# Probabilities scaled on GpSimd by a per-partition scalar operand instead of a broadcast tensor operand

## The chip, the cores and the metric

The kernel runs as one program on all 8 cores of one Trainium2 chip, each with its own rows of the input. The metric is device microseconds of the slowest core. TensorE is PE (its weight loads are PEld), VectorE is DVE, ScalarE is ACT, GpSimd is POOL and SyncE is SP.

## The reference

The layer is an attention block with low-rank queries and keys, followed by a feed-forward block with a low-rank side path, each modulated by shift, scale and gate vectors:

```python
h = _layernorm(x) * (1 + ca) + sa
q = (rmsnorm(h @ w_qa, g_qa) @ w_qb)                   # 32 heads, 128 plain + 64 rotary columns
k_c, k_rope = rmsnorm(kv[..., :64], g_kva), kv[..., 64:]   # kv = h @ w_kva
scores = einsum('bhqd,bhkd->bhqk', query, key_s) * scaling
attn = softmax(scores, axis=-1)
out = einsum('bhqk,bhkd->bhqd', attn, v)
x = x + ga * (out.transpose(0, 2, 1, 3).reshape(b, s, NH * VD) @ w_o)
h = _layernorm(x) * (1 + cb) + sb
x = x + gb * (h @ W.T + bias + lora(h))
```

The batch is 2, a sequence has 512 tokens, the hidden size is 512, and all of it is fp32. The part that matters here is the softmax: each row of exponentials is multiplied by the reciprocal of its sum.

## The kernel before

Each core owns 128 query tokens of one batch row and computes the 512 keys of that row itself. After an opening (modulation, layer norm, latents of queries and keys, up to about 30 us) comes a loop of 32 slots, one head each, in groups of four heads, and then a close (second layer norm and feed-forward). Products that need more precision than fp32r are split in a high and a low part, so most tiles come as `_hi` and `_lo`: ACT writes the high part, and DVE (from PSUM) or POOL (from SBUF) subtracts it from the value for the low part.

The path of head i through the engines is as follows. PE writes `scores` in a PSUM bank (L521, L524, L527). DVE takes the row maximum (`neg_max`, L904). ACT takes the exponential into the SBUF ring `probs` of six buffers and its row sum (L1141). DVE takes the reciprocal `row_rec`, one number per partition (L874). The row is then scaled by it in place. POOL does that for 25 of the 32 heads (L1265, in the slot after the exponential), and DVE for the other 7, every fourth one from slot 7 (L877). Three slots after its scores PE turns the scaled rows (`turn_probs`, L537), ACT and DVE split them in `pt_hi` and `pt_lo` (L1121, L883), and per group PE multiplies them with the key latents (L551), then with the value weights (L565), and projects (`project`, L581 to L583).

Around this each engine has other work in an order that is written out by hand; there is no scheduler, and each engine runs its list strictly in order, waiting on semaphores:

- POOL, in slot i: the scaling of head i-1, then `rope_low` for a group of query weights that is to come (L1207, L1211) where one is due, then `wo_low` of output weights (L1251), from slot 20 on also `wo_low_last` (L1258). Behind the loop it has three more `wo_low` and a few products for the close.
- DVE, in slot i: the reciprocal for head i-1, the maximum of head i, rotary products of the next group (L789 to L793), `pt_lo`, `v_lo` (L889), and pieces of the modulation sums: `sum_chunk` (L716 for the first chunk, L717 for the three others, which read two SBUF tensors, `wm` and `mod_sum`), and the gates (L855, L858, L862).
- PE waits for DVE's rotary products before it turns the queries (L434), and for DVE's `v_lo` before the first `project` of a group (L581).
- SP issues the loads. Those of query weights wait for POOL's L1211, and those of output weights for POOL's L1251.

The lines that the change touches, in POOL's loop over the slots:

```python
n = i - 1
if n >= 0 and not on_vector(n):
    pool.wait_ge(rec_ready, n + 1)
    gp.tensor_tensor(probs[:, n % PROBS, :], probs[:, n % PROBS, :],
                     row_rec[:, n % PROBS:n % PROBS + 1].broadcast_to((P, S)),
                     ALU.mult).then_inc(normed, 1)
```

Of the kernel before, what the change touches and what calls it, by code (L numbers as in the profile page):

```python
# [9 lines left out]
B, S, H = 2, 512, 512  # L10
NH = 32
QR, KVR, RD, ND, VD = 192, 64, 64, 128, 128
P = 128
# [21 lines left out]
PROBS = 6  # L35
# [19 lines left out]
def build(nc, x, x_others, cond, small, w_lat, wq_pack, rope_pack, wv_pack, wo_pack, w_mod, w_mod_a,  # L55
# [8 lines left out]
    with ctx:  # L64
        def sb(name, shape, dt=fp32, where=ctx):
            return where.enter_context(nc.sbuf_tensor(name, shape, dt))
# [69 lines left out]
        row_rec = sb("row_rec", [P, PROBS])  # L136
# [26 lines left out]
        probs = sb("probs", [P, PROBS, S])  # L163
# [56 lines left out]
        def slots():  # L220

            return range(NH)
# [30 lines left out]
        def on_vector(i):  # L253

            return i >= WO_LAG and i % GH == GH - 1
# [107 lines left out]
        def _(pe):  # L363
# [37 lines left out]
            def query(g, half=0):  # L401

                _, heads, cols, bank = query_part(g, half)
                if g > 0:
                    pe.wait_ge(w_hi_ready, 2 * g)
                    pe.wait_ge(w_lo_ready, 2 * g)
                else:
                    pe.wait_ge(first_hi, 2 * half + 1)
                    pe.wait_ge(first_lo, 2 * half + 1)
                pe.wait_ge(rope_hi_ready, g + 1)  # L410
                pe.wait_ge(rope_lo_ready, 2 * (g + 1))
                if g == 0:
                    pe.wait_ge(qlat_hi, 2)
                    pe.wait_ge(qlat_lo, 2)
                else:

                    pe.wait_ge(q_lo_ready, queries_by(g - 1) if g > 1 else 1)
                hi_a = wh[:, g % W_RING, 0, heads].rearrange("p h d -> p (h d)")
                lo_a = wl[:, g % W_RING, heads].rearrange("p h d -> p (h d)")
                hi_lo_b = wh[:, g % W_RING, 1, heads].rearrange("p h d -> p (h d)")  # L420
                mm(bank[:, cols], qa_lo[:, :], hi_a, start=True, stop=False)
                mm(bank[:, cols], qa_hi[:, :], lo_a, start=False, stop=False)
                mm(bank[:, cols], qa_hi[:, :], hi_a, start=False, stop=False)
                if g == 0:
                    pe.wait_ge(first_hi, 2 * half + 2)
                    pe.wait_ge(first_lo, 2 * half + 2)
                mm(bank[:, cols], qb_lo[:, :], hi_lo_b, start=False, stop=False)
                mm(bank[:, cols], qb_hi[:, :], hi_lo_b, start=False, stop=True).then_inc(q_done, 1)

            def turn_query(g, half=0):  # L430
                count, heads, _, bank = query_part(g, half)
                pe.wait_ge(q_roped, count)
                for h in range(heads.start, heads.stop):
                    last = turn(bank[:, h * P:(h + 1) * P], qs[:, h, :], ident[:, :])  # L434
                last.then_inc(qt_done, 1)
# [258 lines left out]
        def _(dve):  # L694
# [100 lines left out]
            def query_low(g, half=0):  # L795
                count, _, cols, bank = query_part(g, half)
                dve.wait_ge(q_hi_ready, count)
                v.tensor_tensor(q_lo[:, g % 2, cols], bank[:, cols], q_hi[:, g % 2, cols].bitcast(fp32),
                                ALU.subtract).then_inc(q_lo_ready, 1)
# [389 lines left out]
        def _(pool):  # L1189
            gp = nc.gpsimd  # L1190
# [12 lines left out]
            def rope_low(g):  # L1203

                pool.wait_ge(rope_hi_ready, g + 1)
                raw = rope_in[:, g % RAW_WQ]
                gp.tensor_tensor(wl[:, g % W_RING, :, KVR:P], raw[:, 0], wh[:, g % W_RING, 0, :, KVR:P].bitcast(fp32),  # L1207
                                 ALU.subtract).then_inc(rope_lo_ready, 1)

                pool.wait_ge(rope_lo_ready, 2 * g + 1)  # L1210
                gp.tensor_tensor(wh[QRB:P, g % W_RING, 1, :, KVR:P], raw[QRB:P, 1],  # L1211
                                 wh[QRB:P, g % W_RING, 1, :, KVR:P].bitcast(fp32), ALU.subtract).then_inc(rope_lo_ready, 1)
                pool.wait_ge(rope_lo_ready, 2 * g + 2)
# [35 lines left out]
            def wo_low(m):  # L1249
                pool.wait_ge(wo_hi_ready, m + 1)  # L1250
                gp.tensor_tensor(wo_lo[:, m % WO_RING, :], wo_in[:, m // GH % 2, m % GH, :],  # L1251
                                 wo_hi[:, m % WO_RING, :].bitcast(fp32), ALU.subtract).then_inc(wo_lo_ready, 1)

            def wo_low_last(h):
                pool.wait_ge(wo_hi_last_ready, h + 1)
                pool.wait_ge(q_done, queries_by(G - 1))
                hi, lo = wo_split(NH - GH + h)
                gp.tensor_tensor(lo, wo_last[:, h, :], hi.bitcast(fp32), ALU.subtract).then_inc(wo_lo_last_ready, 1)  # L1258

            for i in slots():  # L1260
                g, r = divmod(i, GH)
                n = i - 1
                if n >= 0 and not on_vector(n):
                    pool.wait_ge(rec_ready, n + 1)
                    gp.tensor_tensor(probs[:, n % PROBS, :], probs[:, n % PROBS, :],  # L1265
                                     row_rec[:, n % PROBS:n % PROBS + 1].broadcast_to((P, S)),
                                     ALU.mult).then_inc(normed, 1)
                if i + 1 in (2, 3):
                    rope_low(i + 1)
                if i >= WO_LAG:  # L1270
                    wo_low(i - WO_LAG)
                if i - 1 in ABSORBED_IN:
                    rope_low(ABSORBED_IN[i - 1])
                if i in LOW_AT:
                    wo_low_last(LOW_AT.index(i))
# [90 lines left out]
```

## Time and profile before

| | us |
|---|---|
| time, median of 3 runs (lowest to highest) | 151.01 (150.68 to 151.52) |
| span of the profiled execution, slowest core (core 4) | 149.1 |
| spans of the 8 cores | 147.7 to 149.1 |
| PE busy | 135.2 (91%) |
| DVE busy | 121.4 (81%) |
| ACT busy | 100.1 (67%) |
| POOL busy | 89.8 (60%), of which the 25 scalings 26.5 |

The span goes from the first to the last instruction of the profiled core; the time of a run also holds what lies around it, here 1.9 us. Busy shares are averages over an opening, the loop and a close with different limits. The granted TensorE clock is 1.00 of full speed (the upper level, 2.4 GHz) in all stretches.

### The profile page before, as it was taken

The numbers are of one execution on the slowest core, as the hardware profiler recorded it, in microseconds if no ns is written. First come the engines' busy times: TensorE is split into PE (matmuls) and PEld (weight loads), VectorE is DVE, ScalarE is ACT, GpSimd is POOL, SyncE is SP. The second block draws the span as 40 slices with busy tenths as digits, with TensorE's granted clock in tenths as the row PEclk, the third lists the DMA queues.
The fourth block names the chain that finished last, engine by engine and source line by source line (L and its number), as shares of the span: only waits on it lengthen the run. The fifth ranks groups of instructions, "written<-read, shape, count | busy, mean of one in ns | idle before, by whom it ended". The sixth has DMA issues, their size and how long they took to land.

```text
span 149.1 us, 2615 instructions; the slowest of 8 cores (147.7 to 149.1 us)
## 1 busy us (share of the span) xinstructions
PE 135.2 (91%) x833; PEld 114.0 (76%) x833; DVE 121.4 (81%) x268; ACT 100.1 (67%) x230; POOL 89.8 (60%) x94
## 2 busy tenths in 40 slices
PE   0499988999988998999999999999999979999993
PEld 0298877888776676888788877888878858879993
DVE  0489757958999999999997998999999887777612
ACT  3425586977976598696867759786899587751300
POOL 1000079556856687666658756667798899993300
PEclk9999999999999999999999999999999999999999
DMA  4999997498999981474779207935993910000002
GB/s 107 205 288 322 332 339 243 149 228 274 275 313 323 320 296 41 97 253 43 232 202 338 112 8 144 347 134 169 257 348 101 353 49 0 0 2 0 0 4 70
DMA packets 10526, 27.28 MB, mean 183 GB/s; under 512 B 1552, under 2 KB 2320, under 8 KB 9360
## 3 DMA queue, kind: packets, MB, share of 16 engines
q1 hardware_dynamic: 10080, 26.32, 57.8%
q10 hardware_dynamic: 432, 0.79, 2.3%
q8 instruction: 7, 0.11, 0.3%
q14 instruction: 7, 0.06, 0.1%
HBM read 26.84 MB, written 0.26 MB: 182 GB/s over the span
## 4 chain that ended last, share of the span: by engine, by line
PE 38%; DVE 31%; ACT 11%; issue 8%; DMA 7%; SPq 4%; ACTq 0%; DVEq 0%
DMA wm_a<-in_w_mod_a 7%; DVE neg_max L904 6%; PE ps L551 5%; DVE mod_sum L717 4%; DVE pt_lo L883 3%; PE ps L537 3%; PE ps L581 3%; SPq L325 3%; PE ps L687 2%; PE ps L583 2%; PE ps L582 2%; ACT pt_hi L1121 2%; ACT probs L1141 2%; PE ps L521 2%; PE ps L565 2%
## 5 line engine op out<-in xcount | busy, mean ns | idle before, releaser
L1251 POOL TENSOR_TENSOR wo_lo<-wo_in,wo_hi 128x512 fp32r<-128x512 f32 x28 | 37.2, 1332 | 7.6 <-ACT wo_hi L1096 7.6
L1265 POOL TENSOR_TENSOR probs<-probs,row_rec 128x512 f32<-128x512 f32 x25 | 26.5, 1059 | 19.2 <-DVE row_rec L874 18.9
L1141 ACT ACTIVATE probs<-ps,neg_max 128x512 f32<-128x512 f32 x32 | 22.1, 690 | 12.5 <-DVE neg_max L904 12.5
L883 DVE TENSOR_TENSOR pt_lo<-ps,pt_hi 128x512 fp32r<-128x512 f32 x32 | 21.9, 684 | 2.5 <-ACT pt_hi L1121 2.2
L904 DVE TENSOR_REDUCE neg_max<-ps 128x1 f32<-128x512 f32 x32 | 21.6, 676 | 2.5 <-PE ps L527 2.5
L1121 ACT ACTIVATE pt_hi<-ps 128x512 fp32r<-128x512 f32 x32 | 19.2, 599 | 5.9 <-PE ps L537 5.6
L537 PEld LDWEIGHTS ps<-ident,probs 128*128 128x128 f32 x128 | 15.9, 140 | 4.3
L537 PE MATMUL ps<-ident,probs 128*128 128x128 f32 x128 | 19.1, 272 | 0.0
L1096 ACT ACTIVATE wo_hi<-wo_in 128x512 fp32r<-128x512 f32 x28 | 17.8, 634 | 0.2 <-DMA wo_in<-in_wo_pack 0.2
L581 PE MATMUL ps<-wo_hi,v_lo 128*128 128x512 f32 x28 | 12.3, 438 | 2.3 <-issue 1.3
L521 PE MATMUL ps<-kt_hi,q_hi 128*128 128x512 f32 x32 | 14.2, 445 | 0.1
L717 DVE SCALAR_TENSOR_TENSOR mod_sum<-wm,s_col,mod_sum 128x512 f32<-128x512 f32 x12 | 12.6, 1051 | 0.3
L524 PE MATMUL ps<-kt_hi,q_lo 128*128 128x512 f32 x32 | 12.7, 398 | 0.0
L527 PE MATMUL ps<-kt_lo,q_hi 128*128 128x512 f32 x32 | 12.6, 393 | 0.0
L1232 POOL CAST wh<-rope_in 128x512 fp32r<-128x512 f32 x2 | 1.2, 610 | 18.0 <-DMA rope_in<-in_rope_pack 18.0
L583 PE MATMUL ps<-wo_hi,v_hi 128*128 128x512 f32 x28 | 11.1, 395 | 0.0
L582 PE MATMUL ps<-wo_lo,v_hi 128*128 128x512 f32 x28 | 11.0, 393 | 0.0
L551 PE MATMUL ps<-pt_lo,kc 128*128 128x512 f32 x32 | 9.3, 414 | 0.6 <-DVE pt_lo L883 0.6
L551 PE MATMUL ps<-pt_hi,kc 128*128 128x512 f32 x32 | 8.9, 399 | 0.0
L565 PE MATMUL ps<-x_sb,wv_in 128*128 128x128 f32 x64 | 8.5, 276 | 0.0
L383 PEld LDWEIGHTS ps<-wq_in 128*128 128x128 f32 x64 | 8.1, 191 | 0.4
L383 PE MATMUL ps<-wq_in 128*128 128x64 f32 x64 | 8.2, 269 | 0.0
(170 smaller groups left out, 323.5 us busy)
## 6 DMA issues: line engine op xcount, KB each, us to landing
wo_in<-in_wo_pack SPq DMA_DIRECT2D x7, 1024.0 KB, 8.1
wq_in<-in_wq_pack SPq DMA_DIRECT2D x8, 512.0 KB, 10.8
wm<-in_w_mod SPq DMA_DIRECT2D x16, 256.0 KB, 6.7
wm_a<-in_w_mod_a SPq DMA_DIRECT2D x8, 256.0 KB, 10.1
rope_in<-in_rope_pack SPq DMA_DIRECT2D x8, 256.0 KB, 9.9
wv_in<-in_wv_pack SPq DMA_DIRECT2D x8, 256.0 KB, 4.2
wo_last<-in_wo_pack SPq DMA_DIRECT2D x1, 1024.0 KB, 8.0
w_ffn_sb<-in_w_ffn SPq DMA_DIRECT2D x1, 1024.0 KB, 10.9
```

The costliest lines, as they stand in the source:

```text
L521: mm(bank[:, :], q_hi[:, g % 2, cols], kt_hi[:, :], start=True, stop=False)
L537: last = turn(t_bank[i % 2][:, j * P:(j + 1) * P], probs[:, i % PROBS, j * P:(j + 1) * P], ident[:, :])
L551: last = mm(pv_bank[:, :], kc[:, j, :], part[:, g % 2, j].rearrange("p h q -> p (h q)"), start=(part is pt_hi and j == 0), stop=(part is p ...
L581: mm(o_bank[:, :], lo[:, cols], w_hi, start=(m == 0), stop=False)
L717: return v.scalar_tensor_tensor(total, rows, s_col[:, k:k + 1], total, ALU.mult, ALU.add)
L883: v.tensor_tensor(pt_lo[:, g % 2, :, h, :], t_bank[i % 2][:, :].rearrange("p (j q) -> p j q", q=P), pt_hi[:, g % 2, :, h, :].bitcast(fp32) ...
L904: v.reduce_max(neg_max[:, i % PROBS:i % PROBS + 1], s_bank[i % 2][:, :], AX_X, negate=True).then_inc(max_ready, 1)
L1096: a.activation(wo_hi[:, m % WO_RING, :], wo_in[:, m // GH % 2, m % GH, :], ACT.Copy).then_inc(wo_hi_ready, 1)
L1121: a.activation(pt_hi[:, g % 2, :, h, :], t_bank[i % 2][:, :].rearrange("p (j q) -> p j q", q=P), ACT.Copy).then_inc(t_hi_ready, 1)
L1141: a.activation(probs[:, i % PROBS, :], s_bank[i % 2][:, :], ACT.Exp, bias=neg_max[:, i % PROBS:i % PROBS + 1], accum_out=row_sum[:, i % PR ...
L1251: gp.tensor_tensor(wo_lo[:, m % WO_RING, :], wo_in[:, m // GH % 2, m % GH, :], wo_hi[:, m % WO_RING, :].bitcast(fp32), ALU.subtract).then_ ...
L1265: gp.tensor_tensor(probs[:, n % PROBS, :], probs[:, n % PROBS, :], row_rec[:, n % PROBS:n % PROBS + 1].broadcast_to((P, S)), ALU.mult).the ...
```

## The change

The scaling on POOL becomes an instruction that reads one tensor, `probs`, and takes `row_rec` as a scalar operand with one value per partition. Before, it read two tensors, the second of which was `row_rec` repeated 512 times along the row. The values computed, the buffers, the waits and the signals stay as they were. All instructions of all engines stay in their order; on POOL 25 instructions change their kind.

```diff
                 if n >= 0 and not on_vector(n):
                     pool.wait_ge(rec_ready, n + 1)
-                    gp.tensor_tensor(probs[:, n % PROBS, :], probs[:, n % PROBS, :],
-                                     row_rec[:, n % PROBS:n % PROBS + 1].broadcast_to((P, S)),
+                    gp.tensor_scalar(probs[:, n % PROBS, :], probs[:, n % PROBS, :], row_rec[:, n % PROBS:n % PROBS + 1], None,
                                      ALU.mult).then_inc(normed, 1)
```

## Rows read from the trace of the kernel before

**Rows 1.** The page's parts 1 and 4: busy us (share); the chain by engine.
```profile
PE 135.2 (91%) x833; PEld 114.0 (76%) x833; DVE 121.4 (81%) x268; ACT 100.1 (67%) x230; POOL 89.8 (60%) x94
...
PE 38%; DVE 31%; ACT 11%; issue 8%; DMA 7%; SPq 4%; ACTq 0%; DVEq 0%
```

**Rows 2.** Stretches: us, busy us (instructions) of PE, PEld, DVE, ACT, POOL; clock, DMA.
```profile
72.00:106.00 34.00, 34.00 (x193) 28.38 (x192) 32.40 (x63) 25.79 (x58) 22.96 (x21) 1.00 0.63 189
30.00:58.00 28.00, 26.00 (x160) 20.67 (x159) 25.14 (x58) 21.05 (x53) 18.55 (x20) 1.00 0.90 273
```

**Rows 3.** Line L1265 alone: ns min/median/max; below, who waited for it (nobody).
```profile
L1265 POOL TENSOR_TENSOR probs<-probs,row_rec x25: 1032/1041/1486, 31.0 to 124.6; 128x512 f32<-128x512 f32 x25
...
who waited for it (us, times):
```

**Rows 4.** POOL by line and form: busy us, mean ns | idle before, releaser.
```profile
L1232 POOL CAST wh<-rope_in 128x512 fp32r<-128x512 f32 x2 | 1.2, 610 | 18.0 <-DMA rope_in<-in_rope_pack 18.0
...
L1245 POOL CAST kc<-kp 128x256 fp32r<-128x256 f32 x1 | 0.4, 401 | 0.1
L1201 POOL TENSOR_SCALAR_AFFINE_SELECT ident<-ones 128x128 f32<-128x128 f32 x1 | 0.3, 292 | 0.1
...
L1199 POOL MEMSET eps_ln<- 128x1 f32 x1 | 0.1, 98 | 0.0
```

**Rows 5.** Timeline of POOL, 39 to 49 us: start, us taken [idle before <-releaser].
```profile
39.44 1.04 POOL L1265 TENSOR_TENSOR probs<-probs,row_rec 128x512 f32<-128x512 f32 x1 [0.56 <-DVE row_rec L874]
...
41.25 0.73 POOL L1211 TENSOR_TENSOR wh<-rope_in,wh 64x256 fp32r<-64x256 f32 x1
...
45.92 1.04 POOL L1265 TENSOR_TENSOR probs<-probs,row_rec 128x512 f32<-128x512 f32 x1 [2.14 <-DVE row_rec L874]
...
47.73 0.73 POOL L1211 TENSOR_TENSOR wh<-rope_in,wh 64x256 fp32r<-64x256 f32 x1
```

**Rows 6.** Timeline of DVE, 39 to 49 us, line L717 alone.
```profile
41.37 1.16 DVE L717 SCALAR_TENSOR_TENSOR mod_sum<-wm,s_col,mod_sum 128x512 f32<-128x512 f32 x1
...
45.03 0.74 DVE L717 SCALAR_TENSOR_TENSOR mod_sum<-wm,s_col,mod_sum 128x512 f32<-128x512 f32 x1
...
47.85 1.16 DVE L717 SCALAR_TENSOR_TENSOR mod_sum<-wm,s_col,mod_sum 128x512 f32<-128x512 f32 x1
```

**Rows 7.** Timeline of PE, 43 to 58 us: two of its waits.
```profile
44.57 0.66 PE L434 MATMUL ps<-ident,qs 128*128 128x128 f32 x4 [0.56 <-DVE qs L793]
...
57.22 0.47 PE L581 MATMUL ps<-wo_hi,v_lo 128*128 128x512 f32 x1 [0.58 <-issue]
```

**Rows 8.** Timeline of POOL, DVE and PE, 57 to 72 us.
```profile
61.34 1.28 POOL L1251 TENSOR_TENSOR wo_lo<-wo_in,wo_hi 128x512 fp32r<-128x512 f32 x1
...
61.97 2.05 DVE L717 SCALAR_TENSOR_TENSOR mod_sum<-wm,s_col,mod_sum 128x512 f32<-128x512 f32 x2
...
66.63 1.29 DVE L717 SCALAR_TENSOR_TENSOR mod_sum<-wm,s_col,mod_sum 128x512 f32<-128x512 f32 x1
66.64 0.74 POOL L1211 TENSOR_TENSOR wh<-rope_in,wh 64x256 fp32r<-64x256 f32 x1
...
70.43 0.68 DVE L889 TENSOR_TENSOR v_lo<-ps,v_hi 128x512 fp32r<-128x512 f32 x1
...
71.21 0.47 PE L581 MATMUL ps<-wo_hi,v_lo 128*128 128x512 f32 x1 [0.43 <-issue]
```

**Rows 9.** Timeline of ACT, DVE and POOL, 109 to 112 us.
```profile
109.49 0.66 ACT L1096 ACTIVATE wo_hi<-wo_in 128x512 fp32r<-128x512 f32 x1
...
110.31 0.87 DVE L717 SCALAR_TENSOR_TENSOR mod_sum<-wm,s_col,mod_sum 128x512 f32<-128x512 f32 x1
...
110.58 1.76 POOL L1251 TENSOR_TENSOR wo_lo<-wo_in,wo_hi 128x512 fp32r<-128x512 f32 x1
```

**Rows 10.** Timeline of POOL and PE behind the loop: last `wo_low` and last `project`.
```profile
128.25 4.24 POOL L1251 TENSOR_TENSOR wo_lo<-wo_in,wo_hi 128x512 fp32r<-128x512 f32 x3
...
133.80 0.40 PE L581 MATMUL ps<-wo_hi,v_lo 128*128 128x512 f32 x1
```

## The prediction

> **What bounds the kernel now.** I read the page's busy shares and its chain of waits first. PE is busy 135.2 of 149.1 us, and the chain that ended last runs 38% through PE and 31% through DVE; no step of POOL stands in it, with 60% busy [rows 1]. So POOL bounds nothing by itself. The view of the changed line says the same from the other side: nobody waited for it [rows 3]. That is no accident of one slot, since PE turns the rows of a head three slots after its scores, and POOL scales them one slot after the exponential. A shorter scaling therefore pays nothing directly.
>
> Next come the stretches. From 72 to 106 us PE is busy 34.00 of 34.00 us, whatever the others do. From 30 to 58 us it is busy 26.00 of 28.00, while DVE has 25.14 us of work there [rows 2]. In the early loop PE has 2.0 us of holes, and the holes have DVE's name on them: 0.56 us at 44.57 for the rotary products, and 0.58 us at 57.22 ahead of the first projection, which needs `v_lo` from DVE [rows 7]. A third, 0.43 us at 71.21, stands ahead of the same projection of the next group [rows 8]. What can shorten the kernel is DVE being earlier at these three places.
>
> The timelines of POOL and DVE, laid side by side, show how POOL gets into that. Line L717 reads two SBUF tensors. At 45.03 POOL is idle, and the instruction takes 0.74 us. At 41.37 and at 47.85 it takes 1.16 us [rows 6]: each time POOL had begun an L1211 a tenth of a us earlier, at 41.25 and 47.73, and held it for 0.73 us [rows 5]. The end of L717 is POOL's end plus 0.55 us both times (41.98 and 42.53; 48.46 and 49.01). So DVE stands still until POOL's instruction is over. In both places POOL's list is a scaling and two instructions of `rope_low`, back to back: 1.04 and twice 0.73 us fill the 2.54 us from 39.44 to 41.98 [rows 5]. When the scaling is shorter, the L1211 behind it ends earlier, and L717 too. That is the way in which this change can reach the end.
>
> **The new instruction's cost.** No row shows a tensor-by-scalar instruction on POOL. From below, the nearest row is the cast of the same 128x512 elements, which reads one tensor and writes one: 0.610 us [rows 4]. Half as many take 0.401 us, so a column costs 0.82 ns, and 128 columns would take 0.297 us by that line; the affine select, one tensor in with arithmetic on it, takes 0.292 us for 128 columns [rows 4]. So arithmetic of that sort costs nothing visible beside reading and writing. A second access for 128 scalars I price as the shortest instruction that POOL has, the 128x1 memset, 0.098 us [rows 4]; it may also cost nothing. From above, the nearest row is the instruction it replaces, 1.041 us in the median [rows 3], and the next a product of two full tensors, 1.28 us [rows 8]. I take 0.61 + 0.10 = 0.71 us, since one tensor is read and not two: each of the 25 scalings becomes 0.33 us shorter, 8.3 us of POOL's 89.8 in all. The bounds for the range are 0.61 (0.43 us shorter) and 1.28 (0.24 us longer).
>
> The Trainium skill ("GPSIMD Engine Reference", section 3.1) gives 769 ns for 512 elements of a tight one-input loop, where the cast's row shows 610. By 0.77 us the saving would be 0.27 us an instruction and the sum below 0.97 us in place of 1.09, which is the same forecast within a tenth.
>
> **What of it reaches the end.** I go from place to place.
>
> First place, 39 to 58 us. The scaling at 39.44 ends 0.33 us earlier, so do the two instructions of `rope_low`, and L717 ends at 42.20 in place of 42.53. The reciprocal, the maximum and the rotary products stand behind it on DVE without a gap, and PE's hole of 0.56 us at 44.57 shrinks by 0.33. At 45.92 the scaling waited for a reciprocal (idle 2.14 us, [rows 5]), which itself now comes 0.33 earlier; with its own 0.33 the L1211 ends at 47.80 in place of 48.46. L717 asks for its turn at 47.52 and still waits, until 47.80, so it ends at 48.35 in place of 49.01: 0.66 us. PE's hole at 57.22 is 0.58 us, and with what is left of the holes ahead of it there is room for 0.66. Term: 0.66 us.
>
> Second place, 60 to 71 us. PE has no hole there until 71.21. `wo_low` at 61.34 follows a scaling without a gap, and the first of the two L717 at 61.97 waits for it: two of them take 2.05 us where two times 0.74 is 1.48 [rows 8]. This wait shrinks by 0.33. The L717 at 66.63 then asks at 66.30, and that decides more than 0.33: in the trace it came 0.01 us before the L1211 of 66.64 and yet stood until its end (1.29 us against 0.74). Coming at 66.30, it has only the end of the instruction ahead of L1211 before it. `v_lo`, at 70.43 [rows 8] with DVE busy all the way, comes at least 0.43 us earlier, and the hole at 71.21, 0.43 us, closes. Term: 0.43 us, and no more, as the hole has no more.
>
> Rest of the loop. Between 72 and 106 us I count nothing, however much DVE wins: PE is full [rows 2], and that is the cover under which the waits behind `wo_low` go. From 106 us on I count nothing either, since gains and losses can both occur there (first rival). The close is not touched: POOL's three `wo_low` run until 132.49, and PE takes the last of them with L581 at 133.80 [rows 10]; being earlier with them frees nothing.
>
> SP's queue: loads wait for L1211 and L1251, and these come earlier by up to 0.66 us. Nothing stands in the chain for that but DMA of the opening, so it is priced at zero; if it were not, it would be a gain.
>
> Sum: 0.66 + 0.43 = 1.09 us. The sum is made in an execution with a span of 149.1 us, which becomes 148.0; the time around it, 1.9 us up to the median of 151.01, stays. Forecast: 151.01 - 1.09 = 149.9 us.
>
> **Rivals.** First, the gain is given back at another place. The L717 at 110.31 starts 0.27 us before the `wo_low` at 110.58, takes 0.87 us nearly undisturbed, and it is POOL that waits (1.76 against 1.28 us). This `wo_low` can begin when ACT's `wo_hi` is there, at 109.49 + 0.66 = 110.15 [rows 9]. With a scaling 0.33 us shorter ahead of it POOL is ready at 110.25, before DVE; then DVE waits until 110.25 + 1.28 = 111.53, ends 0.55 later, and loses about 0.9 us against 111.18, in a part of the loop that ends with a wait of PE for DVE and ACT. It decides from 0.27 us of shortening on, or not at all if DVE too is earlier there. In full it gives 151.01 - 1.09 + 0.9 = 150.8; with the second place failing as well, 151.2. Against it speaks that PE has been full up to 106, so that DVE may come in with the same lead as POOL. The Trainium skill ("SBUF — State Buffer", section "Who interferes with whom") puts it as a rule that the order of issue decides which of the two engines blocks, not the shape of the operation. This trace bears it out in both directions: 1.16 us of DVE at 41.37, 1.76 us of POOL at 110.58.
>
> Second, slower than before: the new instruction takes longer than the old one. Where each scaling takes as long as POOL's product of two full tensors, 1.28 us, it is 0.24 us longer, and the places above go the other way: L1211 and so L717 end 0.24 and 0.48 us later by 49 us (PE's holes grow, nothing covers it), and 0.24 at the second place, where the hole grows too: 151.01 + 0.72 = 151.7 us. At 1.5 us it would be 0.46 x 3 = 1.4, or 152.4. It decides from 1.041 us on. For it speaks only that no row shows the instruction, and that a GpSimd instruction's time is that of its program; against it speak both rows with one input.
>
> Third, the new instruction takes the time of the old, because the old one already reads its second operand from one place (1.041 against 1.28 us, so it has some of the advantage): 151.0 us.
>
> **How the numbers follow.** Forecast 149.9 with 0.53; first rival, 150.8 to 151.2, with 0.24; second, 151.7 to 152.4, with 0.16; third with 0.07. The forecast's own range: below, 0.61 us an instruction gives 0.86 + 0.43 = 1.29, and if the rest of the loop also passes on one shift of 0.43 at each of its two ends, 2.15 and 148.9; above, 150.4, if the second place gives nothing (0.66 alone). The range goes from 148.9 to 152.0: it takes in the first and third rival and the second up to about 1.37 us an instruction, and leaves out some 5 in 100 below and 10 above. A difference of 0.5%, 0.75 us, is about what a measurement of this kernel can tell from none. Faster than 150.25: the forecast, less a few hundredths for its upper end, 0.51. Within: the first and third rival and that end, 0.32. Slower: the second, 0.17.
>
> **What would show it.** In the profile after: the group of L1265 at 0.6 to 0.8 us, x25, POOL's busy time at about 81.5; L717 near 42 and 48 us ending earlier by a third of a us and by two thirds; the hole ahead of L581 at about 70 us gone; PE still full from 72 to 106. The first rival shows as a long L717 near 110 us and a `wo_low` of 1.28 beside it. The forecast is wrong if L1265 lies above 1.04, or if L717 keeps its waits although L1265 is short; then what holds DVE is not what I think.

## The result: slower by 4.2%, and the profile after

| | before | after |
|---|---|---|
| time, median of 4 runs (lowest to highest), us | 151.19 (150.68 to 151.52) | 157.44 (157.02 to 157.92) |
| ratio, 95% interval | | 1.0416 (1.0384 to 1.0448) |
| spans of the 8 cores in the profiled execution, us | 147.7 to 149.1 | 153.2 to 155.8 |

The change costs 6.25 us where 1.09 us of gain was forecast. One run each of e4, e7, e9 and e10 below was slow, with a lower clock on some cores (157.36, 164.86, 159.71 and 163.19 us), and stands in no time or ratio here. The page of the kernel after, on its slowest core (core 2), has in parts 1, 4 and 5:

```profile
PE 138.8 (89%) x833; PEld 116.0 (74%) x833; DVE 123.6 (79%) x268; ACT 100.3 (64%) x230; POOL 104.2 (67%) x94
...
DVE 39%; PE 35%; POOL 12%; issue 8%; DMA 2%; ACT 2%; DVEq 0%
...
L1265 POOL TENSOR_SCALAR probs<-probs,row_rec 128x512 f32<-128x512 f32 x25 | 39.1, 1566 | 14.7 <-DVE row_rec L874 14.3
```

The view of the changed line alone, same kernel (ns lowest/median/highest, then who waited for it):

```profile
L1265 POOL TENSOR_SCALAR probs<-probs,row_rec x25: 1556/1565/1575, 30.9 to 129.7; 128x512 f32<-128x512 f32 x25
who waited for it (us, times):
  PEld ps L537: 2.8, 2
  PE ps L537: 2.0, 2
```

The new instruction takes 1.566 us, against 1.041 in [rows 3]. It is not a third shorter but half as long again: 25 times 0.525 us are 13.1 us, and POOL's busy time went from 89.8 [rows 1] to 104.2. POOL stands in the chain with 12%, where it had no step, and PE now waits for the line that nobody waited for.

Where the time went is told best by the list of PE's idle stretches. From here on all timelines are of core 4, the slowest before (span 149.1 us, after 154.8), so that like stands beside like. Its opening took 0.33 us more in this execution (start of the row maximum of head 3: 37.62 before, 37.95 after), which is taken off below. Before, these are PE's idle stretches in the loop beside the three in [rows 7] and [rows 8]:

```profile
47.99 1.21 PE L551 MATMUL ps<-pt_lo,kc 128*128 128x512 f32 x4 [0.60 <-DVE pt_lo L883]
...
55.98 0.66 PE L434 MATMUL ps<-ident,qs 128*128 128x128 f32 x4 [0.26 <-DVE qs L793]
...
109.24 0.47 PE L581 MATMUL ps<-wo_hi,v_lo 128*128 128x512 f32 x1 [0.32 <-issue]
...
120.56 0.47 PE L581 MATMUL ps<-wo_hi,v_lo 128*128 128x512 f32 x1 [0.98 <-ACT v_hi L1113]
```

After, all of them (timeline of PE, core 4):

```profile
45.15 0.66 PE L434 MATMUL ps<-ident,qs 128*128 128x128 f32 x4 [0.81 <-DVE qs L793]
...
48.57 1.20 PE L551 MATMUL ps<-pt_lo,kc 128*128 128x512 f32 x4 [0.59 <-DVE pt_lo L883]
...
55.20 0.50 PE L521 MATMUL ps<-kt_hi,q_hi 128*128 128x512 f32 x1 [0.26 <-ACT probs L1141]
...
57.31 0.66 PE L434 MATMUL ps<-ident,qs 128*128 128x128 f32 x4 [0.71 <-DVE qs L793]
...
58.55 0.47 PE L581 MATMUL ps<-wo_hi,v_lo 128*128 128x512 f32 x1 [0.58 <-issue]
...
69.23 1.13 PE L565 MATMUL ps<-x_sb,wv_in 128*128 128x128 f32 x8 [0.29 <-DVE wh L766]
...
72.51 0.66 PE L434 MATMUL ps<-ident,qs 128*128 128x128 f32 x4 [0.32 <-DVE qs L793]
...
73.75 0.47 PE L581 MATMUL ps<-wo_hi,v_lo 128*128 128x512 f32 x1 [0.58 <-issue]
...
112.34 0.66 PE L434 MATMUL ps<-ident,qs 128*128 128x128 f32 x4 [0.97 <-DVE qs L793]
...
113.58 0.47 PE L581 MATMUL ps<-wo_hi,v_lo 128*128 128x512 f32 x1 [0.59 <-issue]
...
128.89 0.66 PE L537 MATMUL ps<-ident,probs 128*128 128x128 f32 x4 [0.35 <-POOL probs L1265]
...
131.85 0.66 PE L537 MATMUL ps<-ident,probs 128*128 128x128 f32 x4 [1.61 <-POOL probs L1265]
```

Before, the listed stretches sum to 3.73 us (0.56, 0.60, 0.26, 0.58, 0.43, 0.32, 0.98), after to 7.66. Read by the start of the same PE instruction, the loss grows so: 0.25 us at the first L434 (44.57 to 45.15, less 0.33), 1.00 at the first L581 (57.22 to 58.55), 2.21 at the second (71.21 to 73.75), 4.01 at that of 109.24 (now 113.58). Then 0.98 comes back, as the wait of 120.56 is gone, and the last two rows take 1.96: PE stands still because POOL has not scaled a row. What is left up to 5.4 are gaps too short for the list.

So there are two parts: about 3 us by DVE inside the loop, and about 2 us by POOL itself at the loop's end. In the first part the rows show new collisions. POOL and DVE side by side, core 4, before:

```profile
50.23 1.29 POOL L1251 TENSOR_TENSOR wo_lo<-wo_in,wo_hi 128x512 fp32r<-128x512 f32 x1
...
51.32 0.49 DVE L877 TENSOR_SCALAR probs<-probs,row_rec 128x512 f32<-128x512 f32 x1
```

And after:

```profile
51.56 2.72 POOL L1251 TENSOR_TENSOR wo_lo<-wo_in,wo_hi 128x512 fp32r<-128x512 f32 x2
51.64 1.50 DVE L877 TENSOR_SCALAR probs<-probs,row_rec 128x512 f32<-128x512 f32 x1
...
63.59 1.27 POOL L1251 TENSOR_TENSOR wo_lo<-wo_in,wo_hi 128x512 fp32r<-128x512 f32 x1
63.67 2.60 DVE L717 SCALAR_TENSOR_TENSOR mod_sum<-wm,s_col,mod_sum 128x512 f32<-128x512 f32 x2
```

Before, L877 of head 7 began at 51.32, when the `wo_low` of 50.23 was nearly over, and took 0.49 us. Now `wo_low` begins at 51.56, 0.08 us ahead of L877, which stands until the first of the two ends and takes 1.50 us: 1.0 us of DVE lost. `wo_low` comes 1.00 us later than before (1.33, less the opening's 0.33), and half of that is the length of the scaling just ahead of it. The pair of L717 that took 2.05 us in [rows 8] takes 2.60.

The second part, the end of the loop, POOL alone:

```profile
127.28 1.55 POOL L1265 TENSOR_SCALAR probs<-probs,row_rec 128x512 f32<-128x512 f32 x1
128.81 1.45 POOL L1251 TENSOR_TENSOR wo_lo<-wo_in,wo_hi 128x512 fp32r<-128x512 f32 x1
130.23 1.56 POOL L1265 TENSOR_SCALAR probs<-probs,row_rec 128x512 f32<-128x512 f32 x1
```

No row here has idle time ahead of it: POOL works back to back from the scaling that begins at 110.48 on, where before it still waited 0.56 us for a reciprocal at 118.41. The scaling at 130.23 ends at 131.79, just ahead of PE's 131.85.

### The profile page after: what moved, and what is told of

Same layout as the page of the kernel before. It is cut to its first block, busy times and chain, and to the rows that moved or that the text cites. A ratio compares the mean times of both kernels' runs of the same rounds, so it can differ in the third digit from the quotient of the medians.

```text
span 155.8 us, 2615 instructions; the slowest of 8 cores (153.2 to 155.8 us)
## 1 busy us (share of the span) xinstructions
PE 138.8 (89%) x833; PEld 116.0 (74%) x833; DVE 123.6 (79%) x268; ACT 100.3 (64%) x230; POOL 104.2 (67%) x94
## 4 chain that ended last, share of the span: by engine, by line
DVE 39%; PE 35%; POOL 12%; issue 8%; DMA 2%; ACT 2%; DVEq 0%
DVE neg_max L904 7%; POOL probs L1265 6%; DVE pt_lo L883 5%; DVE mod_sum L717 5%; POOL wo_lo L1251 4%; PE ps L440 4%; PE ps L551 2%; PE ps L473 2%; DMA c_in<-in_cond 2%; PE ps L687 2%; POOL wl L1258 2%; DVE q_lo L798 2%; PE ps L383 2%; DVE wo_last L894 2%; DVE probs L877 2%
## 5 line engine op out<-in xcount | busy, mean ns | idle before, releaser
L1265 POOL TENSOR_SCALAR probs<-probs,row_rec 128x512 f32<-128x512 f32 x25 | 39.1, 1566 | 14.7 <-DVE row_rec L874 14.3
L537 PE MATMUL ps<-ident,probs 128*128 128x128 f32 x128 | 20.2, 282 | 2.0 <-POOL probs L1265 2.0
L537 PEld LDWEIGHTS ps<-ident,probs 128*128 128x128 f32 x128 | 16.4, 145 | 7.0 <-POOL probs L1265 2.8
L717 DVE SCALAR_TENSOR_TENSOR mod_sum<-wm,s_col,mod_sum 128x512 f32<-128x512 f32 x12 | 14.0, 1163 | 0.3
L581 PE MATMUL ps<-wo_hi,v_lo 128*128 128x512 f32 x28 | 12.6, 449 | 1.8 <-issue 1.8
L527 PE MATMUL ps<-kt_lo,q_hi 128*128 128x512 f32 x32 | 12.6, 393 | 0.0
L582 PE MATMUL ps<-wo_lo,v_hi 128*128 128x512 f32 x28 | 11.2, 401 | 0.0
L565 PEld LDWEIGHTS ps<-x_sb,wv_in 128*128 128x128 f32 x64 | 8.0, 197 | 0.9 <-issue 0.9
```

Source lines behind the costliest of these rows:

```text
L537: last = turn(t_bank[i % 2][:, j * P:(j + 1) * P], probs[:, i % PROBS, j * P:(j + 1) * P], ident[:, :])
L565: last = mm(v_bank[:, cols], wv_in[:, g % 2, h, :], x_sb[:, cols], start=True, stop=True)
L717: return v.scalar_tensor_tensor(total, rows, s_col[:, k:k + 1], total, ALU.mult, ALU.add)
L1265: gp.tensor_scalar(probs[:, n % PROBS, :], probs[:, n % PROBS, :], row_rec[:, n % PROBS:n % PROBS + 1], None, ALU.mult).then_inc(normed, 1)
```

## Experiments

Theory A (length): the new instruction is merely longer. All that follows, DVE's waits and the pile-up at the end, would come of any POOL work of the same length at the same place. Theory B (kind): the instruction's form matters beside its length, in that it holds DVE off in another way. And within A it was open how much DVE's collisions carry, and how much the late rows.

**e1_tt_memset.** The old scaling, with a POOL memset of 128x512 behind it, into a tile that nobody reads.

```diff
+                    gp.memset(scratch[:, :], 0.0).then_inc(filled, 1)   # behind the old tensor_tensor
```

> The kernel before with its tensor-by-tensor scaling, and behind each of the 25 scalings a POOL memset of 128x512 fp32 on a scratch tile that nothing reads. By the memsets of 128x1 (98 ns) and 128x128 (204 ns) that is about 0.52 us, so scaling and memset together take 1.56 us, as the changed kernel's scaling does. The length theory (the time is lost because POOL's list is 0.52 us a slot longer, so that what stands behind the scaling comes later, collides with DVE and piles up at the end of the loop): about the changed kernel's time, 156 to 158 us. The rival, that the kind of instruction matters (a one-input scaling disturbs DVE in a way that this pair does not): near the kernel before, under 153 us.

```profile
L1270 POOL MEMSET scratch<- 128x512 f32 x25 | 13.2, 527 | 0.0
```

With 0.527 us behind 1.041 POOL's list is as long as after. Measured 155.05 us, ratio 1.0275 (1.0251 to 1.0299): two thirds of the loss, and so neither what length alone nor what the rival had led to expect. What is not the same is when the row is ready, 0.5 us earlier than in the kernel after; PE waited for POOL only once, 1.2 us. That left the last third to B, or to the order in which scaling and extra time come.

**e2_tt_320.** The opposite direction: the old form on 320 of the 512 columns (the other 192 stay unscaled), to see what the forecast's shortening is worth.

```diff
-                    gp.tensor_tensor(probs[:, n % PROBS, :], probs[:, n % PROBS, :], ...broadcast_to((P, S)),
+                    gp.tensor_tensor(probs[:, n % PROBS, 0:320], probs[:, n % PROBS, 0:320], ...broadcast_to((P, 320)),
```

> The kernel before with the tensor-by-tensor scaling over 320 of the 512 columns, about 0.71 us by its rate: the duration that the prediction gave to the new instruction. 192 columns of 25 heads stay unscaled. It shows what the prediction's second half was worth: by the prediction's places 151.0 - 1.1 = about 149.9 us (149.0 to 150.3). The rival, that what is won is given back at another place where the work behind the scaling then meets DVE: 150.6 to 151.5 us.

The scaling took 0.738 us, 0.30 shorter than before and so close to the 0.71 of the forecast. Measured 148.62 us, ratio 0.9849 (0.982 to 0.9878), a gain of 2.3 us where the forecast's sum was 1.09. All of PE's idle stretches in the loop, core 4 (the opening was 1.00 us shorter in this execution):

```profile
43.26 0.66 PE L434 MATMUL ps<-ident,qs 128*128 128x128 f32 x4 [0.23 <-DVE qs L793]
...
46.68 1.18 PE L551 MATMUL ps<-pt_lo,kc 128*128 128x512 f32 x4 [0.59 <-DVE pt_lo L883]
...
54.34 0.66 PE L434 MATMUL ps<-ident,qs 128*128 128x128 f32 x4 [0.15 <-DVE qs L793]
...
55.58 0.47 PE L581 MATMUL ps<-wo_hi,v_lo 128*128 128x512 f32 x1 [0.59 <-issue]
```

They sum to 1.56 us, 2.17 less than before. L434 comes 0.31 us earlier (44.57 to 43.26, less 1.00) and L581 0.64 us; the waits of 71.21, 109.24 and 120.56 are all gone.

**e3_ts_early and e4_ts_late.** The new form for heads below 20 only, and from head 20 on only.

```diff
+                    if n < 20:        # e4: n >= 20
+                        gp.tensor_scalar(probs[:, n % PROBS, :], probs[:, n % PROBS, :], row_rec[:, n % PROBS:n % PROBS + 1], None, ALU.mult).then_inc(normed, 1)
+                    else:             # the old tensor_tensor
```

> Tensor-by-scalar scaling for heads 0 to 19 on POOL, the old tensor-by-tensor one for heads 20 to 30. The loop theory (DVE loses at the collisions in slots 8 to 24, 2.5 us by slot 20 in the trace, and keeps the loss): 153 to 154 us. The backlog theory (the loss is made where POOL has no gaps, from slot 25 to the end of the loop): under 151.8 us.

> The other half: old scaling for heads 0 to 19, tensor-by-scalar for heads 20 to 30. The loop theory: nearly no loss until slot 24, then 1 to 2 us at the end of the loop, 152 to 153 us. The backlog theory: most of the loss, 155 to 157 us. If the two halves add up to the whole (6.2 us), the parts are independent; if they come to less, the end of the loop needs both.

The early half took 152.99 us, ratio 1.0142 (1.0103 to 1.0181), or +2.1, with no wait of PE for POOL. The late half took 154.21, 154.35 and 156.24 us, ratio 1.0265 (1.0194 to 1.0336); in the first two, with the clock at 1.00 on all cores, that is +3.4, with PE waiting twice for POOL (1.9 us in all). Together that is about the whole (5.5 of 6.25 us, roughly, since the late half's runs lie 2 us apart). Neither half alone is the place: the early one pays without any wait of PE for POOL, the late one in part through POOL's pile-up.

**e5_costs.** The price by itself: six forms of the scaling in one kernel, by turns (run once, 150.79 us; all forms but the first and the last leave out the scaling, part of it, or its true factor).

```diff
+                    kind = n % 6 if n < 24 else 5     # 0: operand row_rec, 512 columns; 1: 256; 2: 128;
+                                                      # 3: constant 0.5, 512; 4: tensor_copy; 5: the old form
```

> One look at what the instruction costs, each form on a line of its own: the scaling of POOL's heads 0 to 23 runs in turn as tensor-by-scalar with the per-partition operand over 512, 256 and 128 columns, tensor-by-scalar with the constant 0.5 over 512, a plain copy over 512, and the old tensor-by-tensor form. The scaling is left out or made wrong for most heads. Price by the column (every element of a tensor-by-scalar is dear on POOL): 512, 256 and 128 columns take 1.56, about 0.86 and 0.50 us, and the constant takes 1.56 as well. Price of the operand (fetching the per-partition operand is dear, the columns run at the copy's rate): about 1.56, 1.36 and 1.25 us, and the constant takes 0.6 to 0.7. The copy takes about 0.61 in both.

```profile
L1277 POOL TENSOR_TENSOR probs<-probs,row_rec 128x512 f32<-128x512 f32 x8 | 8.8, 1098 | 4.6 <-DVE row_rec L874 4.6
L1267 POOL TENSOR_SCALAR probs<-probs,row_rec 128x512 f32<-128x512 f32 x4 | 6.3, 1566 | 5.1 <-DVE row_rec L874 5.0
L1273 POOL TENSOR_SCALAR probs<-probs 128x512 f32<-128x512 f32 x3 | 4.5, 1491 | 4.2 <-DVE row_rec L874 4.2
L1275 POOL COPY probs<-probs 128x512 f32<-128x512 f32 x4 | 2.4, 611 | 1.2 <-DVE row_rec L874 1.1
L1271 POOL TENSOR_SCALAR probs<-probs,row_rec 128x128 f32<-128x128 f32 x4 | 2.4, 603 | 2.4 <-DVE row_rec L874 2.3
L1269 POOL TENSOR_SCALAR probs<-probs,row_rec 128x256 f32<-128x256 f32 x2 | 1.9, 929 | 1.1 <-DVE row_rec L874 1.1
```

The operand is not what is dear: with a constant in its place it is 1.491 us, 0.075 less. The columns are: (1.566 - 0.603) / 384 = 2.5 ns each, with 0.28 us beside them, where the cast's rows gave 0.82 ns [rows 4]. Beside the copy's 0.611 us, one input with a multiplication is another class than one input without arithmetic.

**e6_noshare_tt and e7_noshare_ts.** DVE's sums and gates (L716, L717, L858, L862, L894) become memsets, so that these values are left out and DVE has far fewer instructions to collide with; e6 keeps the old scaling, e7 has the new one.

```diff
-                return v.scalar_tensor_tensor(total, rows, s_col[:, k:k + 1], total, ALU.mult, ALU.add)
+                return v.memset(total, 0.5)      # likewise the other four lines
```

> The kernel before, with DVE's modulation sums, gate products and the gating of the last output weights (lines 716, 717, 858, 862 and 894) replaced by DVE memsets of the same tiles, which read nothing. These sums are left out. It is the base for the next run. If waits of DVE for POOL cost the kernel before time, this is faster than it by 2 us or more: under 149 us.

> The same memsets in place of the DVE instructions, with the tensor-by-scalar scaling on POOL; the sums are left out as in the run before. Collision theory (in the loop the time is lost where DVE's instructions with SBUF operands wait for POOL's products): with most of them gone the longer scaling costs little in the loop, and what is left is the pile-up at its end: at most 3 us over the run before. Length theory (POOL's own longer list delays the others directly): 5 to 6 us over it, as in the original pair.

Measured 147.58 us (ratio to before 0.9778, 0.9733 to 0.9822) and 150.34 us (0.996, 0.9937 to 0.9982). The new form now costs 2.76 us in place of 6.25, of which PE's one wait for POOL is 1.4. So more than half of the loss, 3.5 us, hangs on DVE's instructions that these memsets replaced (they also leave DVE less work, 112.1 us busy in e7 against 123.6 after, so that not all of it need be collisions). And e6 bounds the same waits in the kernel before: with the old form and these memsets it is 3.3 us faster, of which a part may again be DVE's lesser work.

**e9_memset_first.** What e1 left open: the same memset, now ahead of the old scaling, so that the row also comes as late as in the kernel after.

```diff
+                    gp.memset(scratch[:, :], 0.0).then_inc(filled, 1)   # ahead of the old tensor_tensor
```

> The old tensor-by-tensor scaling with the POOL memset (0.53 us) ahead of it, behind the wait for the reciprocal: POOL's list is as long as with the tensor-by-scalar form, and the scaled rows are signalled as late as there. With the memset behind the scaling it was 155.05 us. Length theory in full (what counts is when POOL ends each piece, whatever the instruction is): 156.5 to 158 us, as the changed kernel. The rival, that some of the 2.4 us between 155.05 and 157.44 belongs to the kind of instruction: 154.5 to 155.8 us.

Measured 157.47 us, ratio 1.0425 (1.0396 to 1.0454), against 1.0416 after. PE's waits for POOL, core 4:

```profile
128.56 0.66 PE L539 MATMUL ps<-ident,probs 128*128 128x128 f32 x4 [0.75 <-POOL probs L1270]
...
131.45 0.93 PE L539 MATMUL ps<-ident,probs 128*128 128x128 f32 x4 [1.54 <-POOL probs L1270]
```

The old form with a memset of 0.53 us ahead of it has the new form's time, and PE's two waits with it. The two kernels e1 and e9 differ in nothing but the order of the two instructions, so the 1.5% between them, about 2.3 us, is the order alone: whether the extra time lies ahead of the row or behind it.

**e10_ts_320.** The reverse: the new form, on 320 columns (192 unscaled), which makes it as long as the old one was.

```diff
+                    gp.tensor_scalar(probs[:, n % PROBS, 0:320], probs[:, n % PROBS, 0:320], row_rec[:, n % PROBS:n % PROBS + 1], None, ALU.mult).then_inc(normed, 1)
```

> The tensor-by-scalar scaling over 320 of the 512 columns, by the measured prices 0.28 + 320 x 2.5 ns = about 1.09 us, near the 1.04 us of the old form; 192 columns of 25 heads stay unscaled. Length theory: 0.05 us longer than the kernel before, so 150.9 to 152 us. The rival, that the kind of instruction matters besides its length: over 153 us, or under 150.

```profile
L1265 POOL TENSOR_SCALAR probs<-probs,row_rec 128x320 f32<-128x320 f32 x25 | 27.6, 1105 | 17.9 <-DVE row_rec L874 17.7
```

Measured 151.52 us, ratio 1.0031 (1.0013 to 1.0048), at 1.105 us an instruction against 1.041. Theory B falls as a cause of the lost time: with about the length of the old form, the new form has the time of the old kernel, within 0.5 us. At the rate of the change (6.25 us for 0.525) the 0.064 us more would give 0.8 us, an estimate, so nothing is left over for the kind.

**e8_act_192, e11_act_320, e12_act_512.** Since a shorter POOL list pays, ACT, with 67% busy [rows 1], takes columns of the 25 rows from POOL: 192, 320, or all 512, with the old form on POOL for the rest. The computation is complete.

```diff
+                    act.wait_ge(rec_ready, n + 1)     # ahead of ACT's exponential of head i, n = i - 1
+                    a.activation(probs[:, n % PROBS, 320:], probs[:, n % PROBS, 320:], ACT.Copy,
+                                 scale=row_rec[:, n % PROBS:n % PROBS + 1]).then_inc(normed_act, 1)
```

> A version that computes everything: POOL scales columns 0 to 319 of a head by the old tensor-by-tensor form (0.74 us in the run over 320 columns), and ACT the other 192 by an activation with the reciprocal as its scale, ahead of its next exponential; PE waits for both. The run over 320 columns alone gave 148.6 us. If ACT has the room (67% busy), 148.6 to 150 us; if ACT, full from 105 to 115 us in the trace of before, becomes the bound, 151 to 154 us.

> A version that computes everything: POOL scales 192 columns of a head (about 0.47 us), ACT the other 320 (about 0.57 us by its 0.46 for 192). With 320 on POOL and 192 on ACT it was 148.48 us. If POOL's shorter list goes on paying, 147 to 148.3 us; if ACT (74% busy in that run) begins to bind, 148.5 to 150.5 us.

> A version that computes everything: ACT scales all 512 columns of the 25 heads (about 0.7 us each, 17 us in all) and POOL none. POOL's list is 26 us shorter than before. If only POOL's length mattered, under 147.5 us; with ACT at some 118 us of work in all and in the path between the maximum and the reciprocal, I expect it to bind: 149 to 153 us.

| ACT columns | time, us | ratio, 95% interval | POOL busy, us | ACT busy, us |
|---|---|---|---|---|
| 192 | 148.48 | 0.9833 (0.9775 to 0.9892) | 81.7 | 108.2 |
| 320 | 148.63 | 0.9835 (0.9813 to 0.9857) | 76.6 | 110.1 |
| 512 | 149.32 | 0.9898 (0.9868 to 0.9928) | 64.3 | 113.4 |

The split at 192 columns is the best version found, 2.4 us ahead of the kernel before and 9.0 ahead of the one after. Its page, slowest core, parts 1 and 4:

```profile
PE 135.2 (92%) x833; PEld 114.5 (78%) x833; DVE 118.9 (81%) x268; ACT 108.2 (74%) x255; POOL 81.7 (56%) x94
...
PE 64%; DVE 16%; DMA 7%; SPq 4%; issue 3%; ACT 3%; ACTq 0%
```

It has e2's time (148.62) with all columns scaled, so ACT's 25 additional instructions of 0.459 us cost nothing that shows. Beyond 192 columns POOL gets shorter still, but nothing is won; the intervals of 192 and 320 overlap.

## Why the prediction was wrong, by its own steps

**The price of the new instruction: this step failed.** It was put at 0.71 us, "since one tensor is read and not two", from the cast and from the affine select, of which the prediction said that arithmetic costs nothing visible beside reading and writing. The runs showed 1.566 us, above both bounds (0.61 and 1.28), and 2.5 ns a column (e5) against the cast's 0.82. The row nearest in name (one tensor, one operation) was not of its class, and no row of before was. The Trainium skill's "GPSIMD Engine Reference", section 3.1, has 769 ns for 512 elements as the best case of a tight loop, which the prediction took for a loop with one input; the trace has 1566, twice that, and the measurement decides. The condition that the prediction named, L1265 above 1.04 us, is what happened.

**The bound, and the way in which POOL reaches the end: shown right for a shorter scaling.** Nobody waited for POOL before, and yet POOL's length moves the time, through DVE; in the kernel after, POOL's own two waits come beside that. The kernel e2, with nearly the shortening that was assumed (0.30 for 0.33 us), fits the working of the first place closely:

```profile
39.94 0.73 POOL L1211 TENSOR_TENSOR wh<-rope_in,wh 64x256 fp32r<-64x256 f32 x1
40.37 0.84 DVE L717 SCALAR_TENSOR_TENSOR mod_sum<-wm,s_col,mod_sum 128x512 f32<-128x512 f32 x1
```

L717 ends at 41.21, or 42.21 with the opening's 1.00 put back, where 42.20 was worked out; PE's wait of 0.56 us became 0.23, the 0.33 less that was predicted, and L581 came 0.64 us earlier for a term of 0.66.

**The second place: about right.** Its wait, 0.43 us at 71.21, is gone in e2, where the pair of L717 takes 1.75 us in place of 2.05 and the L717 behind it 0.78 in place of 1.29. By head 14 the row maximum is 1.32 us earlier than before (2.32, less the opening's 1.00); the two terms were 1.09.

**The rest of the loop at nothing: mis-sized, in both directions.** In e2 the waits of 0.32 us at 109.24 and 0.98 us at 120.56 went too, 1.30 us that the sum did not have; PE, full up to 106 us, handed the lead on. In the kernel after the cover held at first: PE was full again behind the wait of 73.75 (31.95 of 32.00 us from 74 to 106 on core 4), and its lag stayed at 2.2 us up to head 23 (L527 at 99.17 before, 101.74 after). DVE went on losing under it: by head 24 its row maximum came 4.02 us later (104.08 to 108.43, less 0.33), and the waits of 112.34 and 113.58 then took PE's lag to 4.01. So the cover puts DVE's losses off only as long as PE has work ahead.

**The close untouched: right, for a longer scaling too.** The L537 for which PE waits last, at 131.85, stands here in the kernel before (core 4):

```profile
126.15 0.60 PE L537 MATMUL ps<-ident,probs 128*128 128x128 f32 x4
```

From there to the end it is 22.95 us before (to 149.1) and 22.95 after (131.85 to 154.8), so POOL's three `wo_low` behind the loop held nobody (the product that reads the last of them is L582 at 134.03, not the L581 that the prediction names). POOL's pile-up, 1.96 us of PE's waits, lies ahead of them, on the last scalings of the loop: there, from 106 us on, the prediction counted nothing, and it had no term for POOL running out of gaps.

**The first rival** (the gain given back at the L717 of 110.31) did take place in e2, and did not decide. Core 4, e2:

```profile
107.44 1.29 POOL L1251 TENSOR_TENSOR wo_lo<-wo_in,wo_hi 128x512 fp32r<-128x512 f32 x1
107.59 1.69 DVE L717 SCALAR_TENSOR_TENSOR mod_sum<-wm,s_col,mod_sum 128x512 f32<-128x512 f32 x1
...
111.06 0.90 DVE L862 SCALAR_TENSOR_TENSOR gates<-gates,mod_sum 128x512 f32<-128x512 f32 x1
...
112.06 0.49 DVE L877 TENSOR_SCALAR probs<-probs,row_rec 128x512 f32<-128x512 f32 x1
```

`wo_low` is in 0.15 us ahead, and L717 takes 1.69 us against 0.87 in [rows 9]: this is the order of issue at work, as the Trainium skill's "SBUF — State Buffer" has it under "Who interferes with whom", and here the trace agrees. Starts a few hundredths of a us apart do not tell the order: as with the 0.01 us of 66.63 in [rows 8], in the kernel after L717 at 41.81 is 0.03 us ahead of L1207 at 41.84 by the trace, and yet takes 1.30 us. In e2 the loss is repaid at once, since the instructions behind it meet less of POOL: L862 took 1.63 us before and takes 0.90, L877 took 1.47 and takes 0.49.

**The second rival** had the sign, the cause and the point from which it decides. Its price, three times the difference, gives 3 x 0.525 = 1.6 us and 152.6; measured were 157.4. It carried the old collisions forward in time, but a longer scaling makes others. The old places lost less than it said: at 41.81 L717 now meets the first instruction of `rope_low` and not the second (0.25 us lost, not 0.52), and at 48.44 nothing is lost. The new ones, L877 at 51.64 the dearest of those shown, and the pile-up at the end were not in it.

## What to carry to other kernels

An instruction form that no row shows has no price until it is run: on GpSimd "one input instead of two" halved the reading and yet cost half as much again, and one kernel with six forms settled it. An engine that nobody waits for can still set the time by when its instructions fall beside those of another; what can be won by that, the listed waits of the engine that is full tell better (3.7 us here, of which a shortening by 0.3 us took 2.2) than the old collisions multiplied by the change. What can be lost, they do not bound: 6.25 us here. Where one engine's list is the lever and another has idle time off the chain, splitting the work by columns (192 of 512 to ScalarE) took 1.7% here.

## What was not expected of the hardware

GpSimd's multiplication by a scalar takes 1.566 us for 128x512 fp32 and its product with a broadcast tensor 1.041. That is told above; two more things were not expected.

DVE's L862 reads two SBUF tensors, and was not held up beside the new instruction. Core 4, after:

```profile
73.82 1.56 POOL L1265 TENSOR_SCALAR probs<-probs,row_rec 128x512 f32<-128x512 f32 x1 [0.29 <-DVE row_rec L874]
...
74.81 0.69 DVE L862 SCALAR_TENSOR_TENSOR gates<-gates,mod_sum 128x512 f32<-128x512 f32 x1
```

All but the last 0.12 us lie beside the scaling, and at 117.84 the whole of 0.70 us (inside the scaling of 117.31 to 118.88), while behind POOL's `wo_low` such an instruction waits, as the L717 of 63.67 shows. The Trainium skill's "SBUF — State Buffer" says under "Who interferes with whom" that a DVE instruction with two SBUF inputs contends with a GpSimd instruction that reads SBUF; these two cases differ from it. They are two, others near the new instruction did take longer (L717 at 114.65 took 1.08 us), and why is open. It helped the new form little, as e10 and e9 show.

The clock of TensorE fell behind the hole that POOL made. Stretches of core 2 and, below, of core 4, after (us, busy us and instructions of PE, PEld, DVE, ACT, POOL; granted clock, DMA share, GB/s):

```profile
128.00:132.00 4.00, 2.03 (x11) 1.56 (x11) 1.28 (x2) 1.27 (x3) 4.00 (x4) 0.91 0.00 0
132.00:136.00 4.00, 4.00 (x21) 3.52 (x20) 1.38 (x2) 2.11 (x4) 4.00 (x4) 0.67 0.00 0
```

```profile
132.00:136.00 4.00, 4.00 (x26) 3.57 (x26) 2.18 (x4) 2.84 (x5) 4.00 (x4) 1.00 0.00 0
```

On core 2 PE was idle for half of the first stretch, and the mean of the second lay at 0.67 of the upper level: from 132 to 134 us the granted clock was 0.50, which is the lower level, 1.2 GHz. Core 4, with PE busy for 2.04 us of the first stretch, stayed at 2.4 GHz. From the L537 behind the last wait to the end core 2 takes 24.5 us (from 131.32 to 155.8) and core 4 22.95. It is a small part of the result: in the one run of four in which no core fell, the time was 157.02 us against the median of 157.44. In e4 the two runs at full clock took 154.21 and 154.35 us, and the one in which three cores fell 156.24.
